# 16-head attention: the softmax shift spread once per head pair and added by VectorE, value products one turn later, the residual in halves

**Trace summary.** How to read it: one execution, slowest core, us unless ns; L and a number is a source line. 1 busy time by engine, 2 the same in 40 slices (tenths; PEclk the granted TensorE clock), 3 DMA queues, 4 the chain that set the end, 5 groups by cost and what they waited for, 6 DMA issues and landing times. The chain is left out here.

```text
span 3732.9 us, 59401 instructions
## 1 busy us (share of the span) xinstructions
PE 3355.6 (90%) x21364; PEld 2240.0 (60%) x21364; DVE 1910.5 (51%) x2695; ACT 1565.6 (42%) x2426; POOL 1976.4 (53%) x1453
## 2 busy tenths in 40 slices
PE   5999999999999999999999999964657999999788
PEld 4665666665666566565666666633435666666577
DVE  3344344345344443534443443426766888888553
ACT  1333334333333333333433433322327878888321
POOL 2666586576667567658656766664213332222232
PEclk9999999999999999999999999986888999999899
DMA  2010010010001101001001000002111111110111
GB/s 83 18 45 26 19 46 28 24 44 26 26 21 37 31 15 53 26 20 43 26 26 47 26 25 15 16 1 90 51 57 45 59 50 45 51 56 29 53 35 34
DMA packets 173531, 137.03 MB, mean 37 GB/s; under 512 B 7264, under 2 KB 163296, under 8 KB 173280
## 3 DMA queue, kind: packets, MB, share of 16 engines
q1 hardware_dynamic: 173280, 133.69, 11.5%
HBM read 116.89 MB, written 16.78 MB: 36 GB/s over the span
## 5 line engine op out<-in xcount | busy, mean ns | idle before, releaser
L350 POOL TENSOR_TENSOR a_total<-a_total,a_p 128x1024 f32<-128x1024 f32 x384 | 915.0, 2383 | 406.9 <-ACT a_p L776 396.1
L934 DVE TENSOR_REDUCE a_most<-a_mx 128x2 f32<-128x1024 f32 x512 | 626.1, 1223 | 970.5 <-PE a_mx L566 970.4
L776 ACT ACTIVATE a_p<-a_st 128x1024 f32<-128x1024 f32 x512 | 497.4, 1023 | 408.0 <-PE a_st L592 407.1
L605 PE MATMUL a_pv<-a_p,a_v 128*64 128x512 f32 x2048 | 495.7, 605 | 0.9 <-ACT a_p L776 0.9
L1936 DVE CUSTOM_DVE_ANT_0 c_masked<-c_slot,c_penalty 128x1024 f32<-128x1024 f32 x256 | 312.7, 1222 | 33.0 <-PE c_slot L1775 28.4
L350 POOL TENSOR_TENSOR a_total<-a_p 128x1024 f32<-128x1024 f32 x64 | 152.7, 2385 | 312.4 <-ACT a_p L776 312.4
L1854 ACT ACTIVATE c_probs<-c_masked,c_shift 128x1024 f32<-128x1024 f32 x256 | 295.0, 1153 | 46.4 <-DVE c_shift L1936 45.0
L497 PE MATMUL a_turn<-a_wvh,a_cTh 128*128 128x256 f32 x1024 | 303.2, 296 | 1.6 <-DVE a_kT1l L905 1.0
L1785 PE MATMUL c_tb<-c_ident,c_probs 128*128 128x128 f32 x2048 | 284.1, 281 | 7.3 <-DVE c_pt L1943 6.6
L1785 PEld LDWEIGHTS c_tb<-c_ident,c_probs 128*128 128x128 f32 x2048 | 222.2, 142 | 113.9 <-issue 52.8
L498 PE MATMUL a_turn<-a_wvl,a_cTh 128*128 128x256 f32 x1024 | 289.8, 283 | 0.0
(11 more groups left out here) (274 smaller groups left out, 6556.5 us busy)
## 6 DMA issues: line engine op xcount, KB each, us to landing
a_wk_raw<-in_L_xattn_Wkv SPq DMA_DIRECT2D x64, 256.0 KB, 2.8
a_wv_raw<-in_L_xattn_Wkv SPq DMA_DIRECT2D x32, 512.0 KB, 4.2
a_ctx_in<-in_ctx SPq DMA_DIRECT2D x30, 512.0 KB, 4.8
a_wq_raw<-in_L_xattn_Wq SPq DMA_DIRECT2D x64, 128.0 KB, 2.7
c_k_in<-in_ctx SPq DMA_DIRECT2D x16, 512.0 KB, 4.4
c_v<-in_ctx SPq DMA_DIRECT2D x16, 512.0 KB, 4.0
a_xn<-in_x SPq DMA_DIRECT2D x8, 512.0 KB, 4.6
a_xo<-in_x SPq DMA_DIRECT2D x8, 512.0 KB, 4.0
```

The source lines that it names most:

```text
L350: nc.gpsimd.tensor_tensor(total[par][:, :, :], before, p[:, k % RING, :, :], ALU.add).then_inc(sum_done, 1)
L605: mm = nc.tensor.matmul(pv[e * DH:(e + 1) * DH, :], v[(j // 2) % 2][:, k, col:col + DH], p[:, k % RING, e, :], start=False, stop=(k == BLO ...
L776: nc.scalar.activation(p[:, k % RING, :, :], st[k % 2][:, :, :], ACT.Exp, scale=SCALE).then_inc(exp_done, 1)
L934: nc.vector.tensor_reduce(most[:, i // QT, i % QT, :], mx[:, :, :], AX_X, ALU.max).then_inc(mx_free, 1)
```

**Old kernel.**

- median of 3 runs: 3732.06 us (3729.13 to 3732.52)
- profiled execution: time, span: 3734.7 us, 3732.9 us
- mean granted TensorE clock, share of full: 0.967
- TensorE busy: 3355.6 us (90%)
- VectorE busy: 1910.5 us (51%)
- ScalarE busy: 1565.6 us (42%)
- GpSimd busy: 1976.4 us (53%)

**Task.**

```python
# x: 8 x 512 x 256, ctx: 8 x 1024 x 512; 16 heads of 64, float32
def xattn_16(x, context):            # x is layer-normalised on the way in
    q = split_heads(x @ Wq) * 64 ** -0.5
    k, v = split(context @ Wkv)      # 16 heads each
    k = concat(null_kv[0], k)        # one more key and value, the same for all
    v = concat(null_kv[1], v)
    out = softmax(q @ k.T) @ v
    out = merge_heads(out) @ Wout
    return (out - mean) * rsqrt(var + 1e-6) * ln_scale + ln_bias

x = x + xattn_16(layernorm(x), ctx)
x = x + ternary_ffn(layernorm(x))
x = x + xattn_8(ctx, layernorm(x), mask)
x = x + gelu_ffn(layernorm(x))
```

**Patch.**

- The four products that opened each turn by writing the shift over the score banks are gone. Once per pair TensorE spreads the shift over 128 partitions into `mx` (a new fill `S`), and ScalarE copies it to SBUF (`shift_all`).
- VectorE adds `shift_all` to each block of scores on the way out of PSUM into `p`; the exponential is then taken in place in SBUF. TensorE's scores wait for these adds (`shifted`) instead of the exponentials.
- The value products of a turn are those of the turn before.
- The looks 2 and 3 of turn 0 stand behind the scores and behind the first fill. The reciprocals (`invert`), in turn 0 before, stand at the ends of turns 1 and 2. GpSimd's `normalise` moves from behind `add` 1 to before `add` 5.
- Output of the batch before moves from pair 1 to pair 2, its normalisation from pair 2 to pair 3, the statistics of the next x from pair 4 to pair 5, and the turned context and x in pairs 5 and 6 change order.
- The residual is loaded and added in two halves (`xh`), in place in `yn`.

```diff
-                out += (["O0", "V1.2", "O1"] if before else ["V1.2"]) + ["V1.3"]
+                out += ["V1.2", "V1.3"]
+            elif j == 2:
+                out += ["O0", "V2.0", "O1", "V2.1"] if before else ["V2.0", "V2.1"]
             elif j < 4:
                 out += [f"V2.{2 * j - 4}", f"V2.{2 * j - 3}"]
             elif j == 4:
                 out += [f"V3.{i}" for i in range(4)]
             elif more:
-                out += ["X0+", "C0+", "X1+", "C1+", "C2+"]
+                out += ["C0+", "C1+", "C2+", "C3+", "X0+"]
         elif not more:
             out = []
         elif j == 6:
-            out = ["C3+", "C4+", "K8.0", "C5+", "Q8", "C6+", "C7+", "V4.0"]
+            out = ["X1+", "C4+", "K8.0", "C5+", "Q8", "C6+", "C7+", "V4.0"]
...
-        out = [f"L{j + 1}.{i}" for i in range(2, CHUNKS)] if j < 7 or more else []
+        out = [f"S{j}"]
+        out += [f"L{j + 1}.{i}" for i in range(2, CHUNKS)] if j < 7 or more else []
...
-        cols = sb("cols", [P, QT, 2, DH])
+        cols = sb("cols", [P, QT, DH + 4])
         rows = [sb(f"pair_rows{i}", [P, S], F32R) for i in range(2)]
         p = sb("p", [P, RING, 2, S])
+        shift_all = sb("shift_all", [P, 2, S])
...
-        yn, xo = xn, sb("xo", [P, QT, D])
+        yn, xh = xn, sb("xh", [P, QT // 2, D])
...
-            def residual(b):
-                if not (isinstance(b, int) and b == 0):
-                    sp.wait_ge(x1_ready, b)
-                    sp.dma_start(x1_dram[bass.ds(b - 1, 1)].rearrange("o p t d -> (o p) t d"), xo[:, :, :]
-                                 ).then_inc(x1_stored, 16)
-                    sp.wait_ge(x1_stored, b * 16)
-                load_x(xo, b, r_loaded)
+            def residual(b, half):
+                wait(sp, r_added, b * 2 + half)
+                alone(sp)
+                sp.dma_start(xh[:, :, :], x_dram[bass.ds(b, 1), :, 2 * half:2 * half + 2, :].rearrange("o p t d -> (o p) t d")
+                             ).then_inc(r_loaded, 16)
+
+            def store_x1(b):
+                sp.wait_ge(r_added, b * 2 + 2)
+                alone(sp)
+                sp.dma_start(x1_dram[bass.ds(b, 1)].rearrange("o p t d -> (o p) t d"), yn[:, :, :]).then_inc(x1_stored, 16)
+                sp.wait_ge(x1_stored, b * 16 + 16)
...
+                if j == 0 and at.before:
+                    pool.wait_ge(turn_full, at.place("O1") + 1)
                 nc.gpsimd.tensor_tensor(oT[:, j % PAIRS, :], pvs[j % 2][:, :], den[:, :], ALU.mult).then_inc(norm_done, 1)
...
-                if step == 2:
+                if step >= 2:
+                    half = slice(2 * step - 4, 2 * step - 2)
                     pool.wait_ge(y_chain, b * 2 + 2)
-                    pool.wait_ge(r_loaded, b * 16 + 16)
-                    nc.gpsimd.tensor_tensor(xo[:, :, :], yn[:, :, :], xo[:, :, :], ALU.add).then_inc(x1_ready, 1)
+                    pool.wait_ge(r_loaded, b * 32 + (16 * step - 16))
+                    nc.gpsimd.tensor_tensor(yn[:, half, :], yn[:, half, :], xh[:, :, :], ALU.add).then_inc(r_added, 1)
...
-                    if j >= 2 or at.before:
-                        normalise(at, j - 2)
...
+                    if j >= 2 or at.before:
+                        normalise(at, j - 2)
...
-            def shift_scores(at, j, d):
-                if d == 0:
-                    pe.wait_ge(mx_free, at.place(f"R{j}") + 1)
-                wait(pe, exp_done, at.block(j, 2 * d))
-                for i in range(2):
-                    for e in range(2):
-                        r = slice(e * DH, (e + 1) * DH)
-                        nc.tensor.matmul(st[i][:, e, :], shift_rows[r, :], rows[j % 2][r, :], start=True, stop=False,
-                                         skip_group_check=True)
+            def spread_shift(at, j):
+                wait(pe, mx_free, at.place(f"S{j}"))
+                for e in range(2):
+                    r = slice(e * DH, (e + 1) * DH)
+                    mm = nc.tensor.matmul(mx[:, e, :], shift_rows[r, :], rows[j % 2][r, :], start=True, stop=True)
+                mm.then_inc(mx_full, 1)
 
             def scores(at, j, k):
                 (q_hi, q_lo), (k_hi, k_lo), m = qT[j % 4], kT[j % 4], slice(k * P, (k + 1) * P)
+                wait(pe, shifted, at.block(j, k) - 1)
                 for n, (a, b) in enumerate(((k_hi, q_hi), (k_hi, q_lo), (k_lo, q_hi))):
                     for e in range(2):
                         r = slice(e * DH, (e + 1) * DH)
-                        mm = nc.tensor.matmul(st[k % 2][:, e, :], a[r, m], b[r, :], start=False, stop=(n == 2),
+                        mm = nc.tensor.matmul(st[k % 2][:, e, :], a[r, m], b[r, :], start=(n == 0), stop=(n == 2),
                                               skip_group_check=True)
                 mm.then_inc(st_full, 1)
...
-                        shift_scores(at, j, d)
-                        if d < 3 and (j < 7 or at.more):
+                        if d == 0:
+                            spread_shift(at, j)
+                        elif d < 3 and (j < 7 or at.more):
                             look(at, j + 1, 2 * d + 2)
-                        if d == 3 and (j < 6 or at.more):
+                        elif d == 3 and (j < 6 or at.more):
                             look(at, j + 2, 0)
                         scores(at, j, 2 * d)
                         scores(at, j, 2 * d + 1)
-                        if d < 3 and (j < 7 or at.more):
+                        if d == 0 and (j < 7 or at.more):
+                            look(at, j + 1, 2)
+                        elif d < 3 and (j < 7 or at.more):
                             look(at, j + 1, 2 * d + 3)
-                        if d == 3 and (j < 6 or at.more):
+                        elif d == 3 and (j < 6 or at.more):
                             look(at, j + 2, 1)
                         between(at, j, d)
+                        if d == 0 and (j < 7 or at.more):
+                            look(at, j + 1, 3)
                         if d == 3 and (j or at.before):
                             null_sums(at, j - 1)
                         if d == 3 and (j < 7 or at.more):
                             turn_rows(at, j + 1)
                         if d == 3 and (j or at.before):
                             sums(at, j - 1)
-                        weighted_values(at, j, 2 * d)
-                        weighted_values(at, j, 2 * d + 1)
+                        if d:
+                            weighted_values(at, j, 2 * d - 2)
+                            weighted_values(at, j, 2 * d - 1)
+                        elif j or at.before:
+                            weighted_values(at, j - 1, BLOCKS - 2)
+                            weighted_values(at, j - 1, BLOCKS - 1)
                         behind(at, j, d)
...
             def exponent(at, j, k):
-                act.wait_ge(st_full, at.block(j, k) + 1)
-                wait(act, pv_done, at.block(j, k) - (RING - 1))
-                back = k - RING
-                if back >= 0:
-                    act.wait_ge(sum_done, at.pair(j) * ADDS + max(back, 1))
-                elif not (isinstance(at.b, int) and at.b == 0 and j == 0):
-                    act.wait_ge(sum_done, at.pair(j - 1) * ADDS + (back + BLOCKS))
-                nc.scalar.activation(p[:, k % RING, :, :], st[k % 2][:, :, :], ACT.Exp, scale=SCALE).then_inc(exp_done, 1)
+                act.wait_ge(shifted, at.block(j, k) + 1)
+                nc.scalar.activation(p[:, k % RING, :, :], p[:, k % RING, :, :], ACT.Exp, scale=SCALE).then_inc(exp_done, 1)
+
+            def store_shift(at, j):
+                act.wait_ge(mx_full, at.place(f"S{j}") + 1)
+                wait(act, shifted, at.block(j, 0))
+                nc.scalar.copy(shift_all[:, :, :], mx[:, :, :]).then_inc(mx_free, 1)
...
-                        if d == 3:
-                            store_pv(at, j)
+                        if d == 0 and (j or at.before):
+                            store_pv(at, j - 1)
...
+            def shift_scores(at, j, k):
+                dve.wait_ge(st_full, at.block(j, k) + 1)
+                if k == 0:
+                    dve.wait_ge(mx_free, at.place(f"S{j}") + 1)
+                wait(dve, pv_done, at.block(j, k) - (RING - 1))
+                back = k - RING
+                if back >= 0:
+                    dve.wait_ge(sum_done, at.pair(j) * ADDS + max(back, 1))
+                elif not (isinstance(at.b, int) and at.b == 0 and j == 0):
+                    dve.wait_ge(sum_done, at.pair(j - 1) * ADDS + (back + BLOCKS))
+                nc.vector.tensor_tensor(p[:, k % RING, :, :], st[k % 2][:, :, :], shift_all[:, :, :], ALU.add
+                                        ).then_inc(shifted, 1)
...
-                        if d < 3 and (j < 7 or at.more):
+                        if d in (1, 2) and (j < 7 or at.more):
                             maximum(at, j + 1, 2 * d + 2)
+                        if d == 3 and (j < 6 or at.more):
```

(132 more changed lines are left out.)

**Estimate beforehand.** TensorE was taken to bound the attention, 290.6 of 300 us. Of 126 us gained if nothing waits, waits leave 35 in pairs 2, 4 and 7; pairs 5 and 6 lose 84: net about 50 slower, 3780 us, range 3680 to 3850.

**Outcome.** Run time went up by 4.4%.

| | before | after |
|---|---|---|
| median of four runs (one more of the kernel before than above) | 3730.60 us | 3892.27 us |
| ratio, 95% interval | | 1.0436 (1.0419 to 1.0452) |
| TensorE busy | 3355.6 us | 3345.6 us |
| VectorE busy | 1910.5 us | 2460.8 us |
| ScalarE busy | 1565.6 us | 1678.1 us |

A forecast was written before the change was run, and what follows sets the result against it.

The forecast's parts named there:

- 126 us are gained if nothing waits.: On TensorE, removing the shift products saves 146 us and the spread costs 20 back: 126 us gained if nothing waits.
- the prediction had 35: Pairs 2, 4 and 7, with more products, keep about 1.5 us each: 35 us gained over eight batches.
- pairs 0 and 3 break even: In pairs 0, 1 and 3, waits of about 2.6 us a pair, against 1 before, leave no gain or loss.
- pair 7, counted on for 1.5: Pair 7, like pairs 2 and 4, has more products and keeps a gain of about 1.5 us.
- An add takes 1.2 us, VectorE about 205 of 300 us.: On VectorE, 512 adds out of PSUM at 1.2 us each add 615 us, filling about 205 of 300 us.
- Pairs 5 and 6 lose 6 us each, 84 in all.: Short transposes there need VectorE, about 8 us a turn against TensorE's 5 to 6: 84 us lost over seven batches.
- priced at 1 us for an ordinary pair: Reciprocals of 1.74 us move to turns 1 and 2; the first delays the next maximum, an estimated 1 us of wait.
- If VectorE's queue keeps up in pairs 5 and 6, 3680 us.: Strongest way to the other side: the 84 us fall away, more of the 126 stays, about 3680 us; faster given 0.28.

**Why the prediction had the direction right and the size wrong.**

The main cause: in pairs 5 and 6, where TensorE prepares the next batch with short transposes, it waits for VectorE, whose operations run in a fixed order. The change put three things into that order, or into the chain that feeds it, ahead of the maxima and low parts that free TensorE's PSUM tiles: the reciprocals, the adds, and a later normalisation of the next x. These two pairs lost 23.1 us in a middle batch and 177 us over all eight; the other pairs gained 28, and 8 were lost at the end of the block. Together that is 156 us, against 155 between the two profiled executions; by the medians the kernel became 161.7 us slower.

- **"126 us are gained if nothing waits."** The products did go, but outside pairs 5 and 6 only 3.1 us a batch were kept, 28 in all; the prediction had 35. That pairs 0 and 3 break even held: they moved by +0.1 and +0.8 us. Pairs 1 and 2, between which the output moved, gained 3.9 us together and pair 4 gained 0.9; pair 7, counted on for 1.5, lost 0.9.
- **"An add takes 1.2 us, VectorE about 205 of 300 us."** An add took 1.216 us; VectorE had 188 of 300 us in a kernel that ran slower. VectorE was never full: it was late at a few points.
- **"Pairs 5 and 6 lose 6 us each, 84 in all."** This is the step that failed. The place and the engine waited for were right, and the loss was mis-sized: 12.1 and 11.0 us, 163 over the seven batches, and 14.5 more in the last batch, which the prediction left out. It was worked out from VectorE's work in a turn, 8 us, against TensorE's 5 to 6. VectorE's work was 5.9 to 7.7 us a turn, and TensorE's turns had taken 6.1 to 11.1 before; what counted was what stood ahead of a maximum, and when. Three parts were missing.
  - *The reciprocals.* Their delay was priced at 1 us for an ordinary pair. In pairs 5 and 6 a reciprocal takes 1.74 us and 1.5 to 1.6 of them lie on the path, in three or four turns a batch. Moved alone into the kernel before, without any add, to the same place in pairs 2 to 7, they cost 98 us. In the change, moving them into VectorE's idle time gave 60 us back; in the change without its adds 86.
  - *The clock.* The prediction gave no price to TensorE's clock. Behind the longest wait the granted clock was 0.54 in place of 1.00, and eight value products took 3.2 to 3.6 us in place of 1.9. With the reciprocals alone moved, four waits of 1.9 us in place of 0.3 explain 6.4 us a batch; the four turns grew by 12.9. In these pairs 12.6 us of TensorE's work then ran at half clock, which costs an estimated 6.3 and makes up the rest. The Trainium skill, TensorE: Matmul & The Clock Gate, section "HAM oscillation — how this bites in real kernels", tells of a matmul kernel that waits for a transfer in each of its 32 K-tiles and pays the change of clock 32 times instead of once. This trace agrees that the price recurs: value products took 3.62 us behind a wait of 2.31, the clock was back at 0.94 over the stretch of the next long wait, 5.15, and behind that one they took 3.21.
  - *The shared row buffer.* The x of the next batch is loaded and normalised later, since the output now occupies its tile longer. GpSimd's 4.84 us of normalisation thus comes ahead of the small difference that ScalarE needs before it may empty the tile of the turned context; VectorE needs that before its maximum. TensorE's wait there was 5.15 us; with the normalisation moved behind that difference it was 2.39, and the kernel 21 us faster. The prediction counted the x statistics on VectorE, and not this chain over four engines.
- **"If VectorE's queue keeps up in pairs 5 and 6, 3680 us."** No run tested this. The nearest is the change with the reciprocals in idle time and the x normalised later: 3809.14 us, with waits of up to 2.5 us behind the adds left. Without the adds, with the shift written in every turn as before and the reciprocals out of the way, the kernel took 3757.9 us, 22 over before. There the turn that waits for GpSimd lost 6.1 us a batch, about 43 in seven batches, and other turns gained.

How much the adds themselves cost, set against the shift products that they replace, depends on what stands beside them: 54 us with the reciprocals at the ends of turns 1 and 2 (161.7 less 107.9), 80 with the reciprocals away (101.8 less 21.9). The parts overlap, since they wait in one queue; a sum of parts taken one at a time need not give the whole.

How the loss splits between wait and clock can be estimated from the traces. In pairs 5 and 6 of a middle batch TensorE was idle for 19.5 us in place of 4.4, 15.1 more. It worked for 23.2 us at half clock, before for none, which costs an estimated 11.6. The shift products that are gone, 0.57 us in each of 8 turns, less 0.34 for the spread in each of two pairs, give 3.9 back. Together that is 22.8 of the 23.1 us. No run held the clock up while keeping the waits, so this split is not shown by experiment.

**What to carry to other kernels.**

Before work is moved from the busiest engine to an emptier one, look at the stretch in which the busiest engine has least to do between two hand-overs, and read there what stands ahead of the operation it waits for: VectorE, busy for 63% of a stretch, still ended last in two pairs of eight. A long operation with slack, such as a reciprocal, belongs where its engine waits for something else, not ahead of an operation that frees a buffer: here that place alone made 98 us. The Trainium skill, Perfetto Trace Analysis, section Optimization Strategy, says that the most contended engine may change between regimes of one kernel. By busy time it did not change here: TensorE led in pairs 5 and 6 too, with 70 us of 89 against VectorE's 55. What changed is how long it waited for VectorE, so busy shares alone would not have shown the loss.

**What the runs showed of the hardware.**

The clock fell behind waits of about 2 us, which the prediction gave no price. In the kernel before with only the reciprocals moved, in the batch shown, the first such wait of 1.90 us left the clock at full speed (eight value products in 1.94 us); behind the second, of 1.86, they took 3.15 us and the stretch was granted 0.63. In the same turns of the kernel before, whose waits were 0.3 us, the clock was 1.00. In the second of these turns more was lost elsewhere than in the wait itself: it grew by 4.1 us, of which 1.6 are the longer wait.
